# Splitting three bias vectors into bf16 parts in the down products' stage instead of in the attention part

### What does this kernel compute?

```python
# layer 0: gated recurrence over 64 steps, then an 8-bit quantized SiLU feed-forward
x = x + L0_ffn(L0_cond(cond, x, W, b, alpha), ...)      # ends in the down product  h @ w_down.T

# layer 1, cond: attention and two-product MLP on logmap0/expmap0 vectors
ff = plin(plin(xm, w_f1, b_f1), w_f2, b_f2)             # plin(x, w, b) = expmap0(logmap0(x) @ w + b)
# layer 1, ffn: both operands rounded to an fp6 grid in blocks of 32
out = xd @ wd.T + bias
x = x + out
```

### Which lines change?

The three `bias(n)` steps on TensorE and the casts on ScalarE move into `ffn`: `bias(0)` in place of the 5 unused products ahead, `bias(1)`, 4 unused products, `bias(2)` and 8 unused products in place of the 30 behind. They use two PSUM banks of their own. The vectors `once`, `twice` and `minus` become kept tiles, set by GpSimd in the first stage. In `attention_mlp` the steps `bias.*` and `part.*` leave the orders, and `warmE.13` becomes `warmE.22`.

```diff
-        KEEPING, TAIL = 5, 30
+        bias_bank = [m.ps(f"pbias{i}", [P, 512]) for i in range(2)]
+        BETWEEN, TAIL = 4, 8
...
-            for n in range(KEEPING):
-                last = nc.tensor.matmul(pq[:, :], k["wgt"][:, 0, 0, 0:P], k["wgt"][:, 0, 0, 0:HR], start=True, stop=True)
-            last.then_inc(warm, 1)
-            pe.wait_ge(warm, 1)
+            def bias(kept):
+
+                if kept:
+                    pe.wait_ge(part_ready, kept)
+                split = slice(0, (kept - 1) * SPLIT + 1)
+                for bank, lhs, rhs, cols in ((bias_bank[0][0:WIDTH, 0:D], k["once"][:, :], k["bsum"][:, 0:D], slice(0, D)),
+                                             (bias_bank[0][0:WIDTH, D:2 * D], k["twice"][:, :], k["bsum"][:, D:2 * D], slice(D, 2 * D)),
+                                             (bias_bank[1][0:WIDTH, 0:D], k["once"][0:1, :], k["bmx"][0:1, :], slice(2 * D, 3 * D))):
+                    last = nc.tensor.matmul(bank, lhs, rhs, start=True, stop=not kept)
+                    if kept:
+                        last = nc.tensor.matmul(bank, k["minus"][split, :], k["parts"][split, cols], start=False, stop=True)
+                last.then_inc(bias_ready, 1)
...
+            bias(0)
...
-            for n in range(TAIL):
-                nc.tensor.matmul(pq[:, :], k["wgt"][:, 0, 0, 0:P], k["wgt"][:, 0, 0, 0:HR], start=True, stop=True)
+            bias(1)
+            unused(BETWEEN)
+            bias(2)
+            unused(TAIL)
...
             nc.scalar.preload_act_table_set("natural_log_exp_and_others")
+            for n in range(3):
+                act.wait_ge(bias_ready, n + 1)
+                row = slice(n * SPLIT, n * SPLIT + 1)
+                nc.scalar.activation(k["parts"][row, 0:2 * D], bias_bank[0][row, :], ACT.Copy)
+                nc.scalar.activation(k["parts"][row, 2 * D:3 * D], bias_bank[1][row, 0:D], ACT.Copy).then_inc(part_ready, 1)
...
-        "bias.0 warmE.13 turn.0 qkv0.0 turn.1 qkv1.0 turn.2 qkv0.1 qkv1.1 turn.3 turn_qk.0 bias.1 sc0.0 "
+        "warmE.22 turn.0 qkv0.0 turn.1 qkv1.0 turn.2 qkv0.1 qkv1.1 turn.3 turn_qk.0 sc0.0 "
...
-        "bias.2 sc0.2 out.1 sc1.2 pv0.2 pv1.2 turn_qk.3 joined.0 out.2 sc0.3 warmE.1 pv0.3 sc1.3 joined.1 "
+        "sc0.2 out.1 sc1.2 pv0.2 pv1.2 turn_qk.3 joined.0 out.2 sc0.3 warmE.1 pv0.3 sc1.3 joined.1 "
...
-        "xln2.0 xln4.0 part.0 xln6.0 ut.0 norm_u.0 ysq0.0 ut.1 norm_u.1 ysq1.0 ut.2 rn.0 norm_u.2 ysq0.1 "
-        "keys0.0 ysq1.1 part.1 ex0.0 norm_u.3 rn.1 rd0.0 ex1.0 ut.3 ysq1.2 ysq0.2 keys0.1 rd1.0 rn.2 ex0.1 "
-        "ysq0.3 nsy.0 norm_y.0 sq_a.0 ex1.1 rd0.1 th.0 keys0.2 id.0 rd1.1 ysq1.3 ba.0 ex0.2 rn.3 part.2 nsy.1 "
+        "xln2.0 xln4.0 xln6.0 ut.0 norm_u.0 ysq0.0 ut.1 norm_u.1 ysq1.0 ut.2 rn.0 norm_u.2 ysq0.1 "
+        "keys0.0 ysq1.1 ex0.0 norm_u.3 rn.1 rd0.0 ex1.0 ut.3 ysq1.2 ysq0.2 keys0.1 rd1.0 rn.2 ex0.1 "
+        "ysq0.3 nsy.0 norm_y.0 sq_a.0 ex1.1 rd0.1 th.0 keys0.2 id.0 rd1.1 ysq1.3 ba.0 ex0.2 rn.3 nsy.1 "
```

More of the change, by code:

```diff
@@ L56 @@
 SPLIT = 32
+WIDTH = 2 * SPLIT + 1
 def _beta(a, b):
@@ L186, in recurrence @@
         ones_ready = m.sem("ones_ready")
+        split_ready = m.sem("split_ready")
         h_ready = [m.sem(f"h_ready{c}") for c in range(C)]
@@ L541, in _ @@
             pool.memset(k["parts"][:, :], 0.0).then_inc(ident_ready, 1)
+            pool.memset(k["once"][:, :], 1.0).then_inc(split_ready, 1)
+            pool.memset(k["twice"][:, :], 2.0).then_inc(split_ready, 1)
+            pool.memset(k["minus"][:, :], -1.0).then_inc(split_ready, 1)
+            pool.wait_ge(split_ready, 3)
             pool.memset(ada_one[:, :], 0.0).then_inc(ones_ready, 1)
@@ L1046, in ffn @@
         pq, pbb = m.ps("pq", [P, 512]), m.ps("pbb", [P, 512])
-        KEEPING, TAIL = 5, 30
-        warm = m.sem("warm")
+        bias_bank = [m.ps(f"pbias{i}", [P, 512]) for i in range(2)]
+        BETWEEN, TAIL = 4, 8
+        bias_ready, part_ready = m.sem("bias_ready"), m.sem("part_ready")
         ones_ready = m.sem("ones_ready")
@@ L1081, in _, with unused @@
         def _(pe):
-            for n in range(KEEPING):
-                last = nc.tensor.matmul(pq[:, :], k["wgt"][:, 0, 0, 0:P], k["wgt"][:, 0, 0, 0:HR], start=True, stop=True)
-            last.then_inc(warm, 1)
-            pe.wait_ge(warm, 1)
+            def bias(kept):
[9 more added lines that the diff above has]
+                last.then_inc(bias_ready, 1)
+            def unused(count):
+                for n in range(count):
+                    nc.tensor.matmul(pq[:, :], k["wgt"][:, 0, 0, 0:P], k["wgt"][:, 0, 0, 0:HR], start=True, stop=True)
+            bias(0)
             def down(j, n):
@@ L1367 @@
           "Mmod1", "Mmod2", "Mnorm_u", "Msu", "Mus", "Mturn", "Mut", "wide0", "wide1", "quads", "rq", "y2", "Mnsy", "Mnorm_y", "Msy", "Ma", "Mxa", "Msq_a",
-          "Mam", "Mth", "Mgate", "Mid", "Mab", "Mba", "x2", "bmax", "quot", "xd", "turn_xd", "xdt", "mixed", "res", "w12", "bias", "part")
+          "Mam", "Mth", "Mgate", "Mid", "Mab", "Mba", "x2", "bmax", "quot", "xd", "turn_xd", "xdt", "mixed", "res", "w12")
 EITHER = ("a", "Ma", "gate", "Mgate", "xd")
@@ L1411, in attention_mlp @@
         headsum = m.sb("headsum", [P, VW])
-        WIDTH = 2 * SPLIT + 1
-        once, twice, minus = m.sb("once", [P, WIDTH]), m.sb("twice", [P, WIDTH]), m.sb("minus", [P, WIDTH], BF16)
-        ones = once[:, 0:1]
         eps2 = m.sb("eps2", [P, 1])
         ln_eps = m.sb("ln_eps", [P, 1])
-        parts = k["parts"]
+        parts, ones = k["parts"], k["once"][:, 0:1]
         bkA = m.ps("bkA", [P, 2, 1024])
@@ L1582, in _ @@
             c = Chain(pool, s["const_ready"])
-            c.add(pool.memset(once[:, :], 1.0))
-            c.add(pool.memset(twice[:, :], 2.0))
-            c.add(pool.memset(minus[:, :], -1.0))
             c.add(pool.memset(eps2[:, :], EPS * EPS))
@@ L1708, in stage @@
                     if n == g == 0:
-                        pe.wait_ge(s["const_ready"], 8)
+                        pe.wait_ge(s["const_ready"], 5)
                     pe.wait_ge(done[f"ex{n}"], g + 1)
@@ L1740, in stage @@
                         pe.wait_ge(done["w12"], 1)
-                        pe.wait_ge(done["part"], 3)
                     banks["AABB"[at] + "0101"[at]].take(pe, (done["quads"], (g + 1) * GT), (done["y2"], (g + 1) * GT))
@@ L1748, in wide @@
                 return stage
[L1750 to L1765, removed]
             def joined(f):
@@ L1808, in _ @@
                 "pv0": values(0), "pv1": values(1), "out": out_product, "Mturn": turned("M", "Mus"), "wide0": wide(0), "wide1": wide(1),
-                "turn_xd": turn_xd, "mixed": mixed, "joined": joined, "bias": bias, "warmA": warm("A0", wide_bank[0]), "warmE": warm("E", bkE)})
+                "turn_xd": turn_xd, "mixed": mixed, "joined": joined, "warmA": warm("A0", wide_bank[0]), "warmE": warm("E", bkE)})
         @block.scalar
@@ L1813, in xln6 @@
             def xln6(g):
-                act.wait_ge(s["const_ready"], 5)
+                act.wait_ge(s["const_ready"], 2)
                 scales_x.scalar_root(act)
@@ L1952, in root_quad @@
                 nc.scalar.activation(S["rq"], S["lq"], ACT.Exp, scale=-0.5).then_inc(done["rq"], 1)
[L1954 to L1959, removed]
             def w12(g):
@@ L1968, in _ @@
             run(act, ORDER["act"], {
-                "w12": w12, "part": part, "xln2": lambda g: scales_x.scalar_norms(act), "xln4": lambda g: scales_x.scalar_log(act), "xln6": xln6,
+                "w12": w12, "xln2": lambda g: scales_x.scalar_norms(act), "xln4": lambda g: scales_x.scalar_log(act), "xln6": xln6,
                 "norm_u": inverse_norms("", "norm_u", sc, lambda g: u[:, g], (qk, 0), "mod2", 1), "ut": copied("turn", bkC[:, :], turned_to(lambda g: ut[:, g]), "ut"),
@@ L2176, in build @@
             "mask": keep("mask", [P, 2]), "mask4": keep("mask4", [P, 4]), "parts": keep("parts", [P, 3 * D], BF16),
+            "once": keep("once", [P, WIDTH]), "twice": keep("twice", [P, WIDTH]), "minus": keep("minus", [P, WIDTH], BF16),
             "mv": keep("mv", [P, N, 2]), "sq": keep("sq", [P, N, 2]), "ln": keep("ln", [P, N, 1]),
```

### What does the profiler show before the change?

The page is one execution under the profiler, slowest core; times in us unless marked ns, Lnnn a source line. Parts: engine busy times, 40 slices in busy tenths (PEclk is TensorE's granted clock), DMA queues, the critical chain, the costliest instruction groups (busy, mean ns, idle before and its releaser), DMA issues. The chain is left out here.

```text
span 405.1 us, 8688 instructions; the slowest of 8 cores (397.2 to 405.1 us)
## 1 busy us (share of the span) xinstructions
PE 380.0 (94%) x2688; PEld 263.9 (65%) x2688; DVE 309.2 (76%) x863; ACT 262.2 (65%) x770; POOL 230.3 (57%) x466
## 2 busy tenths in 40 slices
PE   8999999999999998999999998989999999988695
PEld 5898899999999996333333343656666665444273
DVE  3566657766667775699999998887786799978872
ACT  1444444445464566999999993235767898878751
POOL 4555567777776652899999981241113243346671
PEclk9999999999999999999999999998888888888778
DMA  6666563323535201960000000048102130000002
GB/s 176 201 200 186 159 179 114 102 54 92 90 83 153 57 2 16 179 121 0 0 2 1 1 2 0 2 82 181 51 2 68 38 105 3 0 0 3 0 27 78
DMA packets 23620, 28.45 MB, mean 70 GB/s; under 512 B 1619, under 2 KB 19222, under 8 KB 23574
## 3 DMA queue, kind: packets, MB, share of 16 engines
q1 hardware_dynamic: 23568, 27.90, 27.5%
q10 hardware_dynamic: 6, 0.00, 0.0%
HBM read 26.75 MB, written 1.15 MB: 69 GB/s over the span
## 5 line engine op out<-in xcount | busy, mean ns | idle before, releaser
L361 PE MATMUL s_gsum<-k_hs,k_w0t 128*128 128x128 f32 x504 | 72.2, 286 | 1.1
L376 PE MATMUL s_gsum<-k_hs,k_w0t 128*128 128x128 f32 x512 | 71.3, 282 | 0.0
L962 ACT ACTIVATE k_rows<-a_pg,k_wxscale 128x512 f32<-128x512 f32 x88 | 66.8, 877 | 0.0
L361 PEld LDWEIGHTS s_gsum<-k_hs,k_w0t 128*128 128x128 f32 x504 | 61.0, 191 | 6.4 <-ACT k_hs L511 5.1
L376 PEld LDWEIGHTS s_gsum<-k_hs,k_w0t 128*128 128x128 f32 x512 | 62.6, 193 | 0.0
L578 POOL TENSOR_SCALAR s_hleak<-k_hs,k_leak 128x128 f32<-128x128 f32 x126 | 49.0, 389 | 21.7 <-ACT k_hs L511 19.4
L511 ACT ACTIVATE k_hs<-s_gsum 128x128 f32<-128x128 f32 x128 | 35.5, 278 | 34.7 <-DVE s_gsum L725 33.9
L913 PE MATMUL a_pg<-a_xq,k_wgt 128*128 128x512 bf16 x160 | 47.8, 380 | 2.9 <-DVE k_rows L1002 1.6
L884 POOL TENSOR_TENSOR k_rows<-a_up,k_rows 128x512 f32<-128x512 f32 x39 | 48.9, 1277 | 2.4 <-ACT a_up L967 2.4
L521 DVE TENSOR_TENSOR s_gsum<-s_gsum,k_hs 128x128 f32<-128x128 f32 x64 | 19.2, 300 | 40.2 <-ACT s_gsum L506 39.7
L1008 DVE TENSOR_REDUCE a_part<-k_rows 128x1 f32<-128x512 f32 x77 | 48.7, 675 | 0.0
(11 more groups left out here) (382 smaller groups left out, 765.7 us busy)
## 6 DMA issues: line engine op xcount, KB each, us to landing
k_hs<-in_x_turned_dram SPq DMA_DIRECT2D x15, 512.0 KB, 6.3
k_rows<-g_rows SPq DMA_DIRECT2D x12, 512.0 KB, 13.6
s_wada<-in_L_cond_w_ada_dram SPq DMA_DIRECT2D x1, 1536.0 KB, 9.4
k_rows<-in_L_cond_w_f_dram SPq DMA_DIRECT2D x1, 1024.0 KB, 9.8
k_rows<-n_L_cond_w_f_turned_dram SPq DMA_DIRECT2D x1, 1024.0 KB, 8.9
k_xm<-in_x_own_dram SPq DMA_DIRECT2D x1, 1024.0 KB, 10.9
t_qbd<-in_L_cond_w_f_dram SPq DMA_DIRECT2D x2, 512.0 KB, 4.8
t_qbd<-n_L_cond_w_f_turned_dram SPq DMA_DIRECT2D x2, 512.0 KB, 6.1
```

The lines of the kernel that those rows point to most:

```text
L361: last = nc.tensor.matmul(gsum[t % 2][c][:, 0:P], k["w0t"][:, kc, c * P:(c + 1) * P], state_in(t, kc), start=False, stop=(kc == C - 1))
L376: nc.tensor.matmul(gsum[t % 2][c][:, 0:P], k["w0t"][:, C + kc, c * P:(c + 1) * P], x_step(t, kc), start=False, stop=False)
L962: nc.scalar.activation(silu[:, n % SILU, :], pg[n % NB][:, :], ACT.Silu, scale=k["wxscale"][:, j:j + 1]).then_inc(silu_ready, 1)
```

### How long did it take before?

| | |
|---|---|
| time, median of 3 runs | 406.56 us (406.29 to 407.28) |
| the profiled execution | 406.9 us, span of its slowest core 405.1 us |
| spans of the cores | 397.2 us (core 6) to 405.1 us (core 3) |
| mean granted TensorE clock | 0.935 (cores 0 to 5), 0.987 (cores 6 and 7) |
| TensorE matmul busy | 380.0 us, 94% |
| VectorE busy | 309.2 us, 76% |
| ScalarE busy | 262.2 us, 65% |
| down products' stage on core 3 | about 251 to 265 us |
| the part behind it | from 265.4 us |

### Faster or slower?

The kernel needs nearly the same time, 0.47% more.

| | before | after |
|---|---|---|
| time, median | 406.48 us (406.29 to 407.28, 4 runs) | 408.75 us (408.58 to 408.82, 4 runs) |
| ratio | | 1.0047, 95% interval 1.0028 to 1.0066 |
| profiled execution, span of its slowest core | 406.9 us, 405.1 us (core 3) | 408.77 us, 407.0 us (core 7) |

405.8 us was forecast, in 404.0 to 407.2. The two medians of the kernel before that stand beside the experiments, 406.75 and 406.9 us, include one execution of 441 us and two of 442 to 443 us in which one die ran at a lower clock; without these they are 406.6 and 406.8 us.

A forecast was written before the change was run, and what follows sets the result against it. TensorE was taken to bound attention without a gap to 323 us, with gates on VectorE, and VectorE to end the down products' stage. 406.56 - 1.1 (attention) + 0.4 (stage) gave about 405.8 us, range 404.0 to 407.2 us.

The forecast's parts named there:

- The waits on VectorE: Attention: work behind both removed bias steps also waits for VectorE's results, so the gain is only 1.1 us.
- the first place: Attention, second bias step before the scores: took 2.46 us, but scores need VectorE's keys, so start only about 0.4 us earlier.
- the second place: Attention, third bias step: the output product behind it needs VectorE's results, ready at 319.87 us; 0.7 us to win.
- The gates: Attention, case for more gain: VectorE's gates move along with earlier TensorE, ScalarE being lighter; up to 3 us back, 403.6 us.
- The longer stage: Down products' stage: new 7.0 us chain from 258.25 us makes TensorE pass VectorE by 0.4 us, handed on by the barrier.
- The step that failed: Attention: bias steps between TensorE's products were taken as pure cost; the second took 2.46 us, the third about as much.
- The way to the other side: Down products' stage: longer ScalarE hand-overs end it 1.5 us later, attention gains nothing: 408.0 us; chance of slower 0.12.

### Why was the prediction wrong?

The prediction took two bias steps out of attention for 1.1 us, added 0.4 us to the down products' stage, and came to 405.8 us. Measured were 408.75 us against 406.48 us.

- **The waits on VectorE were right.** It said that of 2.46 us of bias products the first place gives back only about 0.4 us, as the scores need keys that VectorE finishes at 288.45 us, and that the second place gives 0.7 us, as the output product needs VectorE too. On a core whose clock did not fall, the stretch of attention around both places went from 37.54 to 36.66 us, 0.88 us less in place of 1.1: 0.22 us at the first place, where the scores began 0.21 us after the keys (288.40 against 288.19 us), a hand-over that the prediction left out, and 0.66 us from there to the end of the second. The gates did not move along with TensorE: VectorE finished the keys 3.08 us after their turning began, before and after. The gain of 0.88 us holds for cores at a granted clock of 0.81 only; at 1.00 the stretch was 32.0 us before and 31.95 us with the waits filled, where TensorE had waits of about 0.2 us at both places in the kernel before too.
- **The longer stage was right.** TensorE was to pass VectorE by 0.4 us behind a chain of bias step, cast, bias step and 8 unused products, 7.0 us in all. The chain took 7.24 us and TensorE passed VectorE by 0.73 us. The next part began 1.03 us after VectorE's last operation where it was 0.53 us: 0.50 us more. With 5 unused products instead of 8 the wait was 0.53 us again.
- **The step that failed** is the price of the open wait, and it is the main cause of the slower kernel. The prediction counted the time between the end of TensorE's work and VectorE's keys as time that costs nothing. It saw that the bias step filled a wait (only 0.4 of 2.46 us were to be won) and did not ask what TensorE's clock does when the wait is left empty. TensorE stood still for 2.06 to 2.18 us, and on four of the eight cores the granted clock then fell from 0.81 or 1.00 to 0.50, the lower of its two levels, 1.2 GHz. Eight fp32 products that took 3.44 us took 5.16 us; behind the second place an output product took 3.56 instead of 2.36 us. The stretch became 40.30 us on the slowest core, 2.76 us more than before.
- **That this is the cause was shown from both sides.** With 8 unused products put at each of the two places the changed kernel took 407.0 us, with no fall at these places on any core, beside 406.75 us for the kernel before on that chip. With the second and third bias step and their casts taken out of the kernel before and put nowhere, and its down products' stage untouched, it took 408.84 us beside 406.75 us, and the clock fell to 0.50 at each place on six of the eight cores. With fewer products, fitted to the waits, and 5 in place of 8 unused products at the end of the down products' stage it took 406.55 us beside 408.98 us for the changed kernel on the same chip; the shorter stage alone took 408.79 us, beside 406.75 us for its kernel before.
- **The way to the other side that it named,** hand-overs through ScalarE that make the stage 1.5 us longer (408.0 us), came near the measured 408.75 us, but not by its cause: the stage grew by 0.50 us, and the cast with its hand-over took 0.94 us of the 1.0 us counted.
- **The sum as it should have been** for a core at 0.81: 0.50 us of stage, less 0.88 us, and on top the falls, 3.64 us on core 7 (40.30 - 36.66). That is 3.3 us for that core; the time rose by 2.27 us, as the core that is hit worst need not be the one that reaches the last part latest. Between the two profiled executions the slowest core took 1.9 us more (407.0 against 405.1 us): core 7 entered the last part 0.94 us earlier (264.52 against 265.46 us), took 0.17 us less up to the stretch, 2.76 us more in it and 0.25 us more behind it. Without the falls, 406.48 + 0.50 - 0.88 makes about 406.1 us, an estimate.

The kernel before carried the warning: its timeline shows TensorE without a wait from 275 to 325 us on the cores at 0.81, and its order of work keeps the engine busy with unused products in six other places (`warmE`, `warmA`). In the traces the 0.50 stands at the end of the waits and behind them, and of two cores with waits of 2.06 and 2.07 us one was hit and the other not. The Trainium skill ("TensorE: Matmul & The Clock Gate", section "What's actually happening") says that the gate passes half of the pulses after TensorE has been idle and all of them when it is busy, and that the moment depends on where the hardware's own free-running window stands. The traces agree with the first and fit the second, though none of them shows the window itself.

A level of 0.81 is in every trace here: in this stretch on six cores of the kernel before, on two with the fitted products. The Trainium skill ("TensorE: Matmul & The Clock Gate", section "Seeing it yourself") puts it down to a limit of current that takes a whole die once three of its cores run dense products. Here the whole die was not held: in the profiled execution before, cores 4 and 5 were at 0.81 and cores 6 and 7 of the same die at 1.00, and with the fitted products cores 2 and 3 were at 0.81 and cores 0 and 1 at 1.00.

### What carries over to other kernels?

A piece of real work that stands in TensorE's place of waiting does two jobs: its own, and keeping the clock. When it is moved away, price the place that it leaves: the length of the wait from the gate behind it (2 us here), the products that follow it at a granted clock of 0.50 (eight took 5.16 us where they took 3.44 at 0.81), and whether a few unused products there (here 12 of them, 0.29 us each at 0.81) hold the clock. In a kernel on 8 cores a fall that hits only some of them still sets the time, because the slowest core counts.

### What did the runs show of the hardware?

- Waits of TensorE of 2.06 to 2.19 us were followed by a fall of the granted clock to 0.50 on some cores and not on others, in one execution (4 of 8 cores, and 7 of 8 in another one of the same kernel, whose eighth core had waited 2.22 us). At the second place two waits of 0.88 and 0.94 us with 1.36 us of products between them were followed by a fall on core 7, two of 0.87 and 0.95 us on core 3 were not.
- With the first wait cut to 0.46 us on cores at 0.81 and 0.85 us on cores at 1.00 by unused products the clock held there on all 8 cores.
- At the first place the fall lasted nearly 7 us on core 7 and about half as long on cores 0, 1 and 4. With the one at the second place it cost core 7 3.64 us and core 4 2.62 us (39.28 - 36.66).
